# Eight-core transformer stack: the orders of all engines set anew, two constants issued by another queue, ScalarE's function table loaded ahead of a transfer

## The chip, the cores and the metric

The kernel runs on the 8 NeuronCores of one Trainium2 chip. Every core takes 2 of the 16 sequences and runs the same program on them, with all weights loaded by each core for itself. There is no exchange between cores. The metric is the device time in microseconds of the slowest core. Engines are named as in the profile: PE (TensorE), DVE (VectorE), ACT (ScalarE), POOL (GpSimd), SP (SyncE, which only issues transfers here).

## The reference

Four layers, each a cross attention and a feed-forward part, each added to `x` of shape 16 x 128 x 256 behind a layer norm. Cut to the part in which the change begins, and the frame:

```python
def _L0_xattn_ref(ref_feat, sup_feat, W_fc, b_fc, W_q, b_q, W_k, b_k, W_v, b_v):
    sup = jax.nn.relu(sup_feat @ W_fc.T + b_fc)      # from the context
    ref = jax.nn.relu(ref_feat @ W_fc.T + b_fc)      # from the normalised x
    q = (ref @ W_q.T + b_q).reshape(bs, N1, 16, 16)
    k = (sup @ W_k.T + b_k).reshape(bs, -1, 16, 16)
    p = softmax(einsum('bqhd,bkhd->bhqk', q, k) / 4)
    ...                                              # values are W_v of sup
    return ref + attn

x = x + _L0_xattn_ref(_layernorm(x), ctx_2048, ...)
x = x + _L0_ffn_ref(_layernorm(x), ...)     # gate per token, the best of 8 picked, rank-8 update
x = x + _L1_xattn_ref(_layernorm(x), ctx_2048, itok, ...)  # 16 heads, latent keys, rotary, window mask
x = x + _L1_ffn_ref(_layernorm(x), ...)     # latent attention, then a mixture of 1 + 7 experts
x = x + _L2_xattn_ref(_layernorm(x), ctx_2048, mask0)      # one head
x = x + _L2_ffn_ref(_layernorm(x), ...)     # binarised weight
x = x + _L3_xattn_ref(_layernorm(x), ctx_2048, ctx_2048, mask1, ...)  # 32 heads in 8 groups
x = x + _L3_ffn_ref(_layernorm(x), ...)     # ternarised weights, squared ReLU
```

## The kernel before

Each core holds its two sequences as two streams, 0 and 1, of 128 tokens on 128 partitions. Each layer is cut into steps, such as `('0 k', 0)`: layer 0, keys, stream 0, or `('1f s', 1, 0)`: scores of layer 1's second attention, stream 1, head group 0. Steps that begin with `prep` are work on weights or on the context alone. For each of PE, DVE, ACT and POOL a list (`PE_ORDER`, `DVE_ORDER`, `ACT_ORDER`, `POOL_ORDER`), written out by hand or by a program, sets the order in which that engine issues its part of the steps; a step name thus stands in several lists. Engines run their lists in order, and hand over by semaphores. PE writes its results to two rings of PSUM banks, 4 small (`general_psum`) and 2 large ones (`score_psum`); the order of `PE_ORDER` gives the banks out in turn, and each is free once the engine that reads it is done. A softmax in layers 1 and 3 is a chain: PE scores, DVE scaling and mask and row maximum (lines 756 and 761), POOL subtraction of the maximum (line 501), PE transposes (line 1078), ACT exponential (line 610), PE averages of the values.

`WARM` is a table of matmuls of ones with ones that PE issues ahead of a step, as padding, and that nobody reads. At the start they stand ahead of the first transpose (14) and ahead of `0 sup` of stream 0 (8). In the profile each of these matmuls is two records.

The transfers of the first microseconds stand in two queues. SP issues `x` and the transposed context `cxT` of stream 0, then both of stream 1, then `rows`, the mask inputs of both streams and the weights in the order of their use. ACT issues, ahead of all its arithmetic, the identity, the first projection's weights (`fc`), the weights of keys, queries and values of layer 0, and the constants `const` (rotary tables, indices) and `constb` (identity and causal mask in bf16). The first function that ACT computes makes it load its function table; no other table is loaded later.

Steps that the prediction names: `0 sup` and `0 ref` are the first projection of context and of `x` (line 1085), `0 k` the keys (line 1085, from `tB`, with `w`), `prep sel` a preparation that POOL makes of `w0f` and PE sums (lines 465 and 1147), `masks` POOL's eight instructions for the masks (lines 475 to 482), `prep sums` the sums of absolute values of `w3f` (ACT, line 559), `prep 3` the ternarisation of `w3f` (DVE, lines 828 and 829, once for each of two matrices), `prep signs` (ACT, line 570), `prep ln1` (ACT, line 576), `prep ln2` (ACT, lines 583 and 585), `prep 2` (ACT, line 564, and DVE), `1 av` the averages of layer 1 (DVE, lines 974 and 976), `prep cx` the sum over a context (line 1101).

## Time and profile before

| | us |
|---|---|
| runs shown | 198.99 and 211.36, median 205.17 |
| the profiled execution | 195.15 |
| its span, slowest core (5) | 193.4 |
| spans of the 8 cores | 191.3 to 193.4 |
| PE busy | 181.1 (94%) |
| DVE busy | 134.8 (70%) |
| ACT busy | 80.1 (41%) |
| POOL busy | 60.5 (31%) |

The span runs from the first to the last instruction of a core. Busy shares are means over stages with different limits; PE's share holds the padding too (15.8 us in `general_psum` and 3.2 us in `score_psum`, line 1115). The granted clock of PE is 1.000 for all cores but one (0.999). Of the span, 57% of the chain that ended last lies on PE and 18% on DVE.

### The profile page before, as it was taken

The page shows a single profiled execution, that of the slowest core. Times are in us where ns is not written, and L with a number is a line of the kernel's source. Part 1 is how long each engine was busy: PE and PEld are TensorE (multiplying, and loading weights), DVE is VectorE, ACT ScalarE, POOL GpSimd, SP SyncE. Part 2 cuts the span into 40 slices and gives each one's busy share as a digit, 9 for nine tenths or more (in the row PEclk, how much of TensorE's full clock was granted, in tenths as well). Part 3 has the DMA queues.
Part 4 walks back from the last instruction along what each step waited for, and adds up shares of the span by engine and source line. Part 5 has one row for each costly group of instructions (what it writes and reads, how often), then busy time and mean ns, then how long its engine had stood idle before and what let it go on. Part 6 is the DMA issues. An engine that isn't in the chain of part 4 may idle for free.

```text
span 193.4 us, 3961 instructions; the slowest of 8 cores (191.3 to 193.4 us)
## 1 busy us (share of the span) xinstructions
PE 181.1 (94%) x1490; PEld 145.0 (75%) x1490; DVE 134.8 (70%) x309; ACT 80.1 (41%) x182; POOL 60.5 (31%) x83
## 2 busy tenths in 40 slices
PE   7689999989999998999979899999999999999894
PEld 7688798956679997898768765547988666587793
DVE  1029978899997899853899426579457799962432
ACT  0333386563579244421334661421542225464220
POOL 5010492209100723400135621010114577770200
PEclk9999999999999999999999999999999999999999
DMA  6885999999810000000000000000000000000001
GB/s 93 205 247 164 313 284 404 281 333 324 287 49 3 3 0 0 3 0 0 5 0 0 0 3 0 0 0 0 3 2 0 2 3 0 0 3 3 0 0 54
DMA packets 4738, 14.86 MB, mean 77 GB/s; under 512 B 1040, under 2 KB 2832, under 8 KB 4208
## 3 DMA queue, kind: packets, MB, share of 16 engines
q1 hardware_dynamic: 3712, 13.15, 21.3%
q10 hardware_dynamic: 1008, 1.46, 3.8%
q8 instruction: 12, 0.20, 0.5%
q14 instruction: 6, 0.05, 0.1%
HBM read 14.35 MB, written 0.26 MB: 76 GB/s over the span
## 4 chain that ended last, share of the span: by engine, by line
PE 57%; DVE 18%; issue 11%; POOL 6%; DMA 5%; ACT 1%; SPq 0%; DVEq 0%; POOLq 0%
PE general_psum L1078 11%; PE general_psum L1093 10%; PE score_psum L1093 8%; DMA x_in<-in_x 5%; DVE shifted L756 5%; PE general_psum L1402 4%; DVE peak L761 3%; PE general_psum L1314 3%; PE score_psum L1085 2%; PE general_psum L1328 2%; PE score_psum L1262 2%; POOL shifted L501 2%; PE score_psum L1181 2%; PE general_psum L1375 2%; PE score_psum L1382 2%
## 5 line engine op out<-in xcount | busy, mean ns | idle before, releaser
L501 POOL TENSOR_TENSOR shifted<-shifted,peak 128x1024 f32<-128x1024 f32 x16 | 31.1, 1943 | 35.2 <-DVE peak L761 35.2
L610 ACT ACTIVATE probs<-general_psum 128x512 f32<-128x512 f32 (+1 forms) x42 | 22.2, 580 | 25.3 <-PE general_psum L1078 25.1
L451 POOL TENSOR_TENSOR rstd<-var_eps,minus_half 128x1 f32<-128x1 f32 (+1 forms) x18 | 10.3, 574 | 68.9 <-DVE var_eps L718 60.3
L1078 PE MATMUL general_psum<-ident,shifted 128*128 128x128 f32 x178 | 23.9, 276 | 0.8 <-POOL shifted L501 0.6
L1078 PEld LDWEIGHTS general_psum<-ident,shifted 128*128 128x128 f32 x178 | 19.6, 141 | 6.2 <-issue 5.6
L761 DVE TENSOR_REDUCE peak<-shifted 128x8 f32<-128x1024 f32 x16 | 19.5, 1220 | 0.6
L1115 PE MATMUL general_psum<-ones 128*128 128x128 f32 x108 | 15.8, 299 | 1.0 <-POOL ones L435 1.0
L756 DVE SCALAR_TENSOR_TENSOR shifted<-score_psum,rstd,mask 128x1024 f32<-128x1024 f32 x12 | 15.3, 1278 | 1.5 <-PE score_psum L1262 1.4
L1115 PEld LDWEIGHTS general_psum<-ones 128*128 128x128 f32 x108 | 14.4, 211 | 2.3 <-issue 1.3
L1093 PE MATMUL score_psum<-wm,zT 128*128 128x512 f32 x32 | 14.5, 595 | 0.0
L526 ACT ACTIVATE zT<-general_psum 128x256 f32<-128x256 f32 x20 | 7.7, 385 | 14.0 <-PE general_psum L1078 11.9
L526 ACT ACTIVATE big<-general_psum 128x512 f32<-128x512 f32 x16 | 8.9, 596 | 8.4 <-PE general_psum L1078 8.4
L1328 PE MATMUL general_psum<-probs,values 128*32 128x128 f32 x256 | 9.7, 277 | 0.8 <-ACT probs L610 0.6
L1093 PEld LDWEIGHTS score_psum<-wm,zT 128*128 128x128 f32 x32 | 5.8, 190 | 5.8 <-issue 5.7
L1328 PEld LDWEIGHTS general_psum<-probs,values 128*32 128x32 f32 x256 | 6.3, 109 | 3.9 <-issue 2.3
L1078 PE MATMUL general_psum<-ident,big 128*128 128x128 f32 x48 | 7.4, 277 | 1.9 <-DVE big L988 1.0
L1078 PEld LDWEIGHTS general_psum<-ident,big 128*128 128x128 f32 x48 | 5.5, 141 | 4.1 <-issue 2.5
L713 DVE BATCH_NORM_STATS2 stats<-x_in 128x6 f32<-128x256 f32 x2 | 0.9, 428 | 9.5 <-DMA x_in<-in_x 9.5
L526 ACT ACTIVATE narrow_out<-general_psum 128x512 f32<-128x512 f32 x8 | 4.8, 598 | 6.6 <-PE general_psum L1328 6.6
L1314 PE MATMUL general_psum<-values,probs 128*128 128x65 f32 x64 | 7.4, 274 | 0.0
L799 DVE RECIPROCAL inverse<-general_psum 128x16 f32<-128x16 f32 x8 | 2.0, 255 | 7.6 <-PE general_psum L1078 7.6
L1314 PEld LDWEIGHTS general_psum<-values,probs 128*128 128x128 f32 x64 | 7.3, 192 | 0.0
(252 smaller groups left out, 385.9 us busy)
## 6 DMA issues: line engine op xcount, KB each, us to landing
wm<-in_wm SPq DMA_DIRECT2D x1, 3072.0 KB, 33.7
w1o<-in_w1o SPq DMA_DIRECT2D x1, 2560.0 KB, 22.7
w1q<-in_w1q SPq DMA_DIRECT2D x1, 1280.0 KB, 16.3
w3f<-in_w3f SPq DMA_DIRECT2D x1, 1280.0 KB, 15.7
w1f<-in_w1f SPq DMA_DIRECT2D x1, 842.0 KB, 24.5
w<-in_w ACTq DMA_DIRECT2D x3, 256.0 KB, 10.5
w<-in_w SPq DMA_DIRECT2D x1, 704.0 KB, 34.3
rows<-in_rows SPq DMA_DIRECT2D x1, 652.0 KB, 12.1
```

The lines of the kernel that those rows point to most:

```text
L451: G.tensor_tensor(rstd[s][:, 0:n], var_eps[s][:, 0:n], minus_half[:, 0:n], ALU.pow).then_inc(power_out[s], 1)
L501: G.tensor_tensor(out, out, spread(peak[s][:, at:at + GROUP], P), ALU.subtract).then_inc(shift_ready[s], 1)
L526: S.activation(out, source(bank), ACT.Copy).then_inc(emptied(*job), 1)
L610: S.activation(probs_of(s, layer, g, a)[:, 0:n], bank[:, 0:n], ACT.Exp, scale=EXP_SCALE[layer])\
L756: V.scalar_tensor_tensor(out=out, in0=heads(bank[:, :], n), scalar=scaled(s, layer), in1=repeat(mask, n), op0=ALU.mult, op1=ALU.add)\
L761: ins = V.tensor_reduce(top, out, X_AXIS, ALU.max)
L1078: ins = T.transpose(bank[:, b * P:b * P + P], source[:, b * P:b * P + P], ident)
L1093: ins = T.matmul(out, actT[:, b * P:b * P + P], w[:, b * cols + at:b * cols + at + wide], start=(b == 0), stop=(b == n - 1))
L1115: T.matmul(bank[:, 0:P], ones[:, :], ones[:, :], start=True, stop=True)
L1314: ins = T.matmul(bank[:, i * wide:(i + 1) * wide], held[:, i * P:i * P + P], value[:, 0:wide], start=True, stop=True)
L1328: ins = T.matmul(bank[SLOT * row:SLOT * (row + 1), at * P:(at + 1) * P], values[s][:, v * SLOT:(v + 1) * SLOT], probs_of(s, layer, g, n // ...
L1402: ins = T.matmul(bank[:, 0:WIDTH], big[s][:, at:at + P], w_out[:, pair * WIDTH:(pair + 1) * WIDTH], start=(pair == 0), stop=(pair == H1 // ...
```

## The change

Four things. (1) On ACT's queue the transfers of `const` and `constb` go; SP issues them, behind the mask inputs and ahead of `w0f` and all later weights. (2) Ahead of the issue of layer 0's value weights, ACT waits for the ones and copies one column of them to a tile `table_first` that nobody reads; the compiler puts the load of the function table ahead of that copy, and so ahead of that issue. (3) The padding ahead of `0 sup` of stream 0 is 3 matmuls, not 8. (4) The four order lists are set anew; they hold the same steps. In PE's list `0 k` of stream 0 stands ahead of `0 sup` of stream 1.

```diff
 PE_ORDER = [
-    ('0 zT', 0), ('0 sup', 0), ('0 ref', 0), ('0 sup', 1), ('0 k', 0), ('0 q', 0), ('0 k', 1), ('0 zT', 1), ('0 s', 0, 0),
...
+    ('0 zT', 0), ('0 sup', 0), ('0 ref', 0), ('0 k', 0), ('0 sup', 1), ('0 q', 0), ('0 k', 1), ('0 zT', 1), ('0 s', 0, 0),
...
-WARM = {('0 zT', 0): 14, ('0 sup', 0): 8, ('prep out', 0): 7, ('1f kq', 1): 4, ('1f qk', 1): 2, ('1f s', 1, 0): 2,
+WARM = {('0 zT', 0): 14, ('0 sup', 0): 3, ('prep out', 0): 7, ('1f kq', 1): 4, ('1f qk', 1): 2, ('1f s', 1, 0): 2,
...
+        table_first = sb("table_first", 1)
...
+            for name, tile in (("const", const), ("constb", constb)):
+                sp.dma_start(tile[:, :], A[name]).then_inc(loaded[name], 16)
             for name, tile in (("w0f", w0f), ("w1k", w1k), ("w1", w1), ("w1q", w1q), ("w3f", w3f), ("w1o", w1o), ("w1f", w1f), ("wm", wm)):
                 sp.dma_start(tile[:, :], A[name]).then_inc(loaded[name], 16)
...
+                if name == "w0v":
+                    act.wait_ge(ones_ready, 1)
+                    S.activation(table_first[:, :], ones[:, 0:1], ACT.Copy)
                 act.dma_start(w0[:, part], A["w0"][:, part]).then_inc(loaded[name], 16)
-            for name, tile in (("const", const), ("constb", constb)):
-                act.dma_start(tile[:, :], A[name]).then_inc(loaded[name], 16)
             act.wait_ge(memsets_done, 1)
```

Line numbers of the changed kernel are up to 4 higher. The other moves that the prediction speaks of: on PE, `1 k` of stream 1 ahead of that of stream 0, `prep sums` and `0f sel` of stream 1 ahead of `0f onehot` of stream 0, `prep cx` of stream 1 and `3 v` of stream 1 as told there; on POOL, `0 ref rows` of stream 1 ahead of `0f ask` of stream 0, and `masks` of stream 0 behind it; on ACT, `prep sums` ahead of `0f gate` of stream 0.

PE at the start, before and now (`cxT` the context, `zT` the turned `x`, `tB` the projected context, `tA` the projected `x`):

```order
L1115 MATMUL general_psum<-ones 128x128 x14
L1078 MATMUL general_psum<-ident,z 128x128 x2
L1115 MATMUL general_psum<-ones 128x128 x8
L1085 MATMUL general_psum<-cxT,w 128x128 x4
L1085 MATMUL general_psum<-zT,w 128x128 x4
L1085 MATMUL general_psum<-cxT,w 128x128 x4
L1085 MATMUL general_psum<-tB,w 128x128 x4
```

```order
L1119 MATMUL general_psum<-ones 128x128 x14
L1082 MATMUL general_psum<-ident,z 128x128 x2
L1119 MATMUL general_psum<-ones 128x128 x3
L1089 MATMUL general_psum<-cxT,w 128x128 x4
L1089 MATMUL general_psum<-zT,w 128x128 x4
L1089 MATMUL general_psum<-tB,w 128x128 x4
L1089 MATMUL general_psum<-cxT,w 128x128 x4
```

The group on `tB` (the keys of stream 0) has changed places with the second group on `cxT`, and the padding is shorter.

DVE from the rotation of stream 1's queries to the third group of layer 1's scores, before and now (the pass over `w3f` is `prep 3`, `shifted<-score_psum,rstd,mask` begins a group of scores):

```order
L787 TENSOR_TENSOR shifted<-score_psum,const 128x1024
L787 TENSOR_TENSOR probs<-score_psum,const 128x16x32 x2
L966 TENSOR_TENSOR shifted<-shifted,probs 128x1024
L756 SCALAR_TENSOR_TENSOR shifted<-score_psum,rstd,mask 128x1024
L761 TENSOR_REDUCE peak<-shifted 128x8
L756 SCALAR_TENSOR_TENSOR shifted<-score_psum,rstd,mask 128x1024
L761 TENSOR_REDUCE peak<-shifted 128x8
L828 TENSOR_SCALAR w1q<-w3f,ternary 128x1280
L829 SCALAR_TENSOR_TENSOR w3f<-w3f,ternary,w1q 128x1280
L756 SCALAR_TENSOR_TENSOR shifted<-score_psum,rstd,mask 128x1024
```

```order
L832 TENSOR_SCALAR w1q<-w3f,ternary 128x1280
L833 SCALAR_TENSOR_TENSOR w3f<-w3f,ternary,w1q 128x1280
L791 TENSOR_TENSOR shifted<-score_psum,const 128x1024
L791 TENSOR_TENSOR probs<-score_psum,const 128x16x32 x2
L970 TENSOR_TENSOR shifted<-shifted,probs 128x1024
L760 SCALAR_TENSOR_TENSOR shifted<-score_psum,rstd,mask 128x1024
L765 TENSOR_REDUCE peak<-shifted 128x8
L760 SCALAR_TENSOR_TENSOR shifted<-score_psum,rstd,mask 128x1024
L765 TENSOR_REDUCE peak<-shifted 128x8
L857 SCALAR_TENSOR_TENSOR w1f<-general_psum,w1f 128x256 x2
L760 SCALAR_TENSOR_TENSOR shifted<-score_psum,rstd,mask 128x1024
```

The pass over `w3f` has gone ahead of the rotation, and the small step on `w1f` (`prep sums1f`), ahead of that rotation before, stands where the pass was.

ACT from the second stream's compressed queries to layer 1's first exponentials, before and now (`w1q<-w3f` is `prep signs`, `w1f 128x128 x4` is `prep ln1`, the two on `wm` are `prep ln2`, `w2f,alpha` is `prep 2`, `big` takes the turned queries of both streams, `values` those of `1 kv`):

```order
L526 ACTIVATE qcT<-general_psum 96x128
L570 ACTIVATE w1q<-w3f 128x1280
L526 ACTIVATE big<-general_psum 128x512 x4
L583 ACTIVATE w1f<-w1f 128x8
L585 ACTIVATE wm<-wm,w1f 128x2048
L583 ACTIVATE w1f<-w1f 128x8
L585 ACTIVATE wm<-wm,w1f 128x2048
L526 ACTIVATE big<-general_psum 128x512 x4
L526 ACTIVATE values<-general_psum 128x64
L610 ACTIVATE probs<-general_psum 128x512 x4
```

```order
L574 ACTIVATE w1q<-w3f 128x1280
L580 ACTIVATE w1f<-w1f 128x128 x4
L530 ACTIVATE big<-general_psum 128x512 x4
L530 ACTIVATE values<-general_psum 128x64
L530 ACTIVATE big<-general_psum 128x512 x2
L587 ACTIVATE w1f<-w1f 128x8
L589 ACTIVATE wm<-wm,w1f 128x2048
L587 ACTIVATE w1f<-w1f 128x8
L589 ACTIVATE wm<-wm,w1f 128x2048
L568 ACTIVATE w2f,alpha<-w2f_rows 128x256 x2
L614 ACTIVATE probs<-general_psum 128x512 x6
```

The four scalings of `w1f` now stand between the sign pass and the turned queries, and the long scalings of `wm` and `prep 2` stand behind all copies of queries, directly ahead of the exponentials.

## Rows read from the trace of the kernel before

**Rows 1.** The view of the cores: span and mean granted clock of three of the eight cores.

```profile
core 1: 191.3 us, clock 1.000
...
core 5: 193.4 us, clock 1.000
...
core 7: 192.4 us, clock 1.000
```

**Rows 2.** Busy time of the engines in three stretches, core 5, with granted clock and DMA.

```profile
13.00:35.00 22.00, 21.82 (x226) 18.45 (x224) 18.01 (x35) 11.10 (x30) 8.73 (x19) 1.00 0.88 279
...
35.00:45.00 10.00, 9.20 (x77) 7.54 (x78) 8.90 (x41) 5.84 (x15) 2.29 (x5) 1.00 1.02 325
...
63.00:77.00 14.00, 12.73 (x147) 11.79 (x144) 13.22 (x17) 4.95 (x12) 6.79 (x4) 1.00 0.01 1
```

**Rows 3.** Timeline of core 5, TensorE, 0 to 24 us: start, duration, what, idle before.

```profile
5.97 1.95 PE L1115 MATMUL general_psum<-ones 128*128 128x128 f32 x16
...
9.63 1.16 PE L1085 MATMUL general_psum<-cxT,w 128*128 128x128 f32 x8 [1.72 <-DMA w<-in_w]
...
12.36 1.13 PE L1085 MATMUL general_psum<-cxT,w 128*128 128x128 f32 x8 [0.67 <-DMA cxT<-in_ctxT]
...
13.32 1.06 PE L1085 MATMUL general_psum<-tB,w 128*128 128x128 f32 x8
...
16.31 1.16 PE L1135 MATMUL score_psum<-big,zT 32*128 32x256 f32 x16
```

**Rows 4.** Timeline of core 1, 6 to 9.5 us: ScalarE's table load, TensorE.

```profile
6.53 1.28 ACT L526 ACT_TABLE_LOAD   x1 [6.53 <-PE general_psum L1078]
...
8.07 1.06 PE L1085 MATMUL general_psum<-cxT,w 128*128 128x128 f32 x8
```

**Rows 5.** Timelines of core 0 (first row) and core 7 (second row), TensorE.

```profile
1.01 6.29 PE L1115 MATMUL general_psum<-ones 128*128 128x128 f32 x28 [1.01 <-POOL ones L435]
...
15.30 1.16 PE L1135 MATMUL score_psum<-big,zT 32*128 32x256 f32 x16
```

**Rows 6.** The DMA view, issues: KB each, median us from issue to landing.

```profile
w<-in_w ACTq DMA_DIRECT2D x3, 256.0 KB, 10.5
...
w0f<-in_w0f SPq DMA_DIRECT2D x1, 272.0 KB, 12.3
...
const<-in_const ACTq DMA_DIRECT2D x1, 270.0 KB, 12.5
```

**Rows 7.** Timeline of core 5, GpSimd and TensorE's use of its products, 20 to 31 us.

```profile
21.79 0.29 POOL L465 TENSOR_TENSOR sel_prod<-w0f 128x64 f32<-128x64 f32 x1 [8.80 <-DMA w0f<-in_w0f]
...
25.34 0.63 PE L1147 MATMUL general_psum<-sel_prod,ones 128*128 128x136 f32 x4
...
30.77 0.57 POOL L451 TENSOR_TENSOR rstd<-var_eps,minus_half 128x1 f32<-128x1 f32 x1 [1.67 <-DVE var_eps L718]
```

**Rows 8.** Timeline of core 5, ScalarE, 34 to 70 us.

```profile
36.48 1.27 ACT L559 ACTIVATE w_out<-w3f 128x1280 f32<-128x1280 f32 x1
...
49.68 1.27 ACT L576 ACTIVATE w1f<-w1f 128x128 f32<-128x128 f32 x4
...
53.73 1.26 ACT L570 ACTIVATE w1q<-w3f 128x1280 bf16<-128x1280 f32 x1
...
57.78 2.00 ACT L585 ACTIVATE wm<-wm,w1f 128x2048 f32<-128x2048 f32 x1
...
68.59 1.80 ACT L610 ACTIVATE probs<-general_psum 128x512 f32<-128x512 f32 x3 [4.49 <-PE general_psum L1078]
```

**Rows 9.** Timeline of core 5, VectorE's two long ternary instructions.

```profile
48.60 1.62 DVE L829 SCALAR_TENSOR_TENSOR w3f<-w3f,ternary,w1q 128x1280 f32<-128x1280 f32 x1
...
67.21 3.07 DVE L829 SCALAR_TENSOR_TENSOR w3f<-w3f,ternary,w1q 128x1280 f32<-128x1280 f32 x1
```

**Rows 10.** Waits of TensorE, 55 to 77 us: total, times, longest.

```profile
PE general_psum L1078 <- DVE big L976: 0.9, 2, 0.5
```

**Rows 11.** Timeline of core 5, TensorE: the sum over the second context.

```profile
137.31 0.61 PE L1101 MATMUL general_psum<-cxT,ones 128*128 128x128 f32 x4
```

More of the change, by code:

```diff
@@ L85 @@
 PE_ORDER = [
[5 rows of a table removed]
-    ('prep sums',), ('0f sel', 1), ('1 zT', 0), ('prep out', 0), ('prep out', 1), ('0f onehot', 1), ('1 qc', 0),
[16 rows of a table removed]
[22 rows of a table added]
 ]
@@ L112 @@
     ('0 ask', 0), ('0 z', 0), ('0 ask', 1), ('0 z', 1), ('0 k', 0), ('0 k', 1), ('0 s', 0, 0), ('0 s', 0, 1),
[13 rows of a table removed]
[12 rows of a table added]
+    ('store', 0), ('store', 1),
 ]
 ACT_ORDER = [
[7 rows of a table removed]
[7 rows of a table added]
     ('1f kq', 0), ('1 o', 1), ('1f rows', 0), ('1f qk', 0), ('1f zT', 1), ('1f kq', 1), ('1f rows', 1), ('1f qk', 1),
[2 rows of a table removed]
[2 rows of a table added]
     ('1f gu', 0, 0), ('1f gu', 0, 1), ('1f m', 0, 0), ('1f router', 1), ('1f gu', 1, 0), ('1f m', 0, 1), ('1f gu', 1, 1),
     ('1f m', 1, 0), ('2 zT', 0), ('1f m', 1, 1), ('3 k', 1), ('2 t', 0, 0), ('3 k', 0), ('2 zT', 1), ('2f zT', 0),
[4 rows of a table removed]
[4 rows of a table added]
 ]
 POOL_ORDER = [
[L150 to L151 removed]
+    ('0 ask', 0), ('0 ask', 1), ('prep sel',), ('0 ref rows', 0), ('0 ref rows', 1), ('0f ask', 0), ('masks', 0),
+    ('0f ask', 1), ('1 ask', 1), ('1 ask', 0), ('masks', 1), ('1 shift', 0, 0), ('1 shift', 0, 1), ('1 shift', 1, 0),
     ('1 shift', 1, 1), ('1f ask', 0), ('1f ask', 1), ('1f shift', 0, 0), ('1f shift', 0, 1), ('1f shift', 1, 0),
     ('1f shift', 1, 1), ('1f res', 0), ('1f h ask', 0), ('1f res', 1), ('1f h ask', 1), ('2 ask', 0), ('2 ask', 1),
[2 rows of a table removed]
[2 rows of a table added]
     ('3 shift', 1, 2), ('3 shift', 1, 3), ('3f ask', 1), ('3f ask', 0),
```

2 lines of the change are left out of this document (removed), and 96 rows, old and new, of tables (ACT_ORDER, DVE_ORDER, PE_ORDER, POOL_ORDER).

## The prediction

> **What bounds the kernel now.** I read the per-core list first. The slowest core, 5, takes 193.4 us, core 7 takes 192.4 and core 1 191.3 [rows 1]. The profiled execution took 195.15 us, so 1.75 us lie around the span. All sums below are made against that execution. The two runs shown beside it took 198.99 and 211.36 (median 205.17), 2 and 8% above it, so the level of a run varies more than anything this change can do. A difference of about 2% is also what a measurement of this kernel can tell from no change.
>
> Next come busy times by stretch [rows 2]. From 13 us on TensorE is hardly idle: 9.20 of 10.00 us busy between 35 and 45, 12.73 of 14.00 between 63 and 77. So reordering can win little but the holes, plus the shift of everything if the start is earlier. That a start shift is handed through is seen between cores. The first score matmul of core 5 comes at 16.31 us, on core 7 at 15.30 [rows 3, 5]. These starts differ by 1.0 us and the spans by 1.0 [rows 1].
>
> The timeline of the start then shows what holds core 5. TensorE ends its padding matmuls (16 records from 5.97, 1.95 us), sits idle for 1.72 us until the first weights (`fc`) land at 9.6, does the support and reference projections of stream 0, and idles 0.67 us until the second context (`cxT` of stream 1) lands at 12.3 [rows 3]. On core 1 it is another chain: the first weights are there already, and the first projection follows the padding at 8.07 [rows 4]. The function table of ScalarE, loaded from 6.53 for 1.28 us, ends only 0.26 us before that, and the copy that the reference projection needs stands behind it.
>
> **The start: keys ahead of the second context.** The keys of stream 0 (`0 k`, one group of 8 records; such groups follow each other by 0.96 us [rows 3]) move ahead of the group that waits for `cxT`. On core 5 they fill the gap: 0.67 us at most, if the key weights are there at 11.6. They are the next transfer behind `fc` on their queue, and before they were needed only at 13.3; that they have landed by then is all the trace shows here. Landing a quarter to one microsecond later than 11.6 would eat that much. I take 0.7 us, with 0 and 0.9 (the whole group out of the way, idle included) as ends. On core 7 there is no such gap behind its first projection, and it gains nothing, but it has 1.0 us to spare.
>
> **The start: padding and table.** The padding ahead of `0 sup` falls from 8 matmuls to 3: 10 records fewer at 1.95 / 16 = 0.12 us, 1.2 us. The table load of 1.28 us leaves the path between the transpose and its copy, because it now stands ahead of the value weights' issue, about 2.6 to 3.9 us, where ScalarE has nothing else. On core 1 both together take up to 1.1 us from the start, since each alone would leave the other. On core 5 they are worth nothing: it waits for `fc` in both kernels. The slowest core sets the time, so the sum has 0 for this part; were the bound on the slowest core like that of core 1, it would be 1.1. The value weights are issued some 1.5 us later. They are first used behind the first scores at 16.31 [rows 3], and loads of their kind took 10.5 us at the median [rows 6]: issued near 4.1 they are there at 14.6, so I cost it at nothing.
>
> **The two constants on the other queue.** SyncE now issues `const` (270 KB) and the smaller `constb` ahead of `w0f` (272 KB) and all weights behind it; the bytes of both queues together stay the same. `w0f` landed 12.3 us behind its issue [rows 6], so it is the transfer and not the issue that counts. It can land at the same time, if the two queues share a rate, or later by the time of as many bytes as its own: 0 and about 1.2 us are the two ends (both constants over the 279 GB/s that moved between 13 and 35 us [rows 2]). GpSimd gets `w0f` at 21.79 and its six steps of up to 0.29 us are through by 23.2; TensorE uses their products at 25.34 [rows 7]: about 2.2 us of slack, 1.5 with the earlier start. That covers it, narrowly, so 0, with 0.5 us as the far end. GpSimd's masks of stream 0 move from ahead of the power step at 30.77 to behind it; GpSimd was free 1.67 us before that step on core 5 [rows 7], so nothing is gained there on this core.
>
> **35 to 48 us.** The second stream's keys, the weight sums and the second selection come ahead of the first one-hot step. There are 0.80 us of holes to fill in TensorE [rows 2]. Against that, ScalarE's exponential of gate 0 now stands behind both sums of absolute values (the first 1.27 us, from 36.48 [rows 8]). That delays VectorE's pick of stream 0 by 1 to 2 us, and the one-hot transpose with it, but TensorE has the other work in front of it. I take 0.4, half of the holes; the ends are 0.8 and a loss of 0.5.
>
> **63 to 77 us.** The second ternary pass over `w3f` (`prep 3`, 1) leaves its place between the second and third group of layer 1's scores. There its longer half (`L829`) took 3.07 us, beside one of GpSimd's subtractions (`L501`). In the first pass, beside small GpSimd work, the same instruction took 1.62 [rows 9]. It goes ahead of the rotation of stream 1, while GpSimd has no subtraction to do. VectorE thus gets 3.07 - 1.62 = 1.45 us back, and the averages of the values no longer stand behind it. TensorE waited for those averages twice, 0.9 us in all [rows 10], and that goes. What comes late next is ScalarE: its sign pass and scaling (1.26 + 1.27 us) now stand ahead of the copy of the turned queries of stream 0 , and the two `wm` scalings (2.00 us each) and `prep 2` stand directly ahead of the first exponentials, which started at 68.59 after 4.49 us without work [rows 8]. So ScalarE was free from 64.1; with 4.0 us of scalings, some 0.6 for their small parts and about 1 for `prep 2` behind that it is ready at 69.7, up to 1.1 us later than before. Half of the 0.9 is given back: 0.4, with ends of 1.3 (all holes in the stretch, 14.00 - 12.73 [rows 2]) and a loss of 0.8.
>
> **Later.** The sum over the second context (`prep cx`, 1, at 137.31, 0.61 us with its overlap [rows 11], some 0.4 without) leaves the place right ahead of layer 2's first scores, where ScalarE's copy was almost ready, for a place at 114.6 that `3 v`, 1 vacates; `3 v` goes into the latency-bound stretch ahead of layer 3's scores, where padding stands now. That is worth 0.2, with ends 0 and 0.5. The swaps in layer 1f and in the last averages exchange equal work; I cost them at 0, hidden behind VectorE, which is busy there without a hole.
>
> **Sum.** 0.7 + 0 + 0 + 0.4 + 0.4 + 0.2 = 1.7 us less: 195.15 - 1.7 = 193.45, say 193.5 us. With all good ends it is 0.9 + 0.8 + 1.3 + 0.5 = 3.5: 191.7. With all bad ends it is 0 + 0.5 + 0.5 + 0.8 lost: 197.0.
>
> **Rivals.** *Given back* (195.2): ScalarE is the one that everything waits for around 57 and 69 us, both later by 0.7 or more, and the start and the hole filling are absorbed there. For it speaks that three pieces of preparation (1.26, 1.27 and over 4 us) were moved directly ahead of steps TensorE needs; against it, ScalarE had 4.49 us of idle time ahead of 68.59 [rows 8].
>
 With 3 padding matmuls TensorE has been idle from about 6.8 to 9.6 on core 5 instead of 1.72 us. If the clock falls, the six groups up to the first scores (48 records) cost 4.8 us more, of which the wait for `cxT` hides a little: 195.15 - 1.7 + 4.5 = 198. It decides from an idle stretch longer than the 1.72 us that the trace shows without a fall. The Trainium skill (TensorE: Matmul & The Clock Gate, What's actually happening) says that the lower level is the default and that idling brings it back; by that rule alone the shorter padding speaks against the change. No row here shows a fall.
>
> *The loads behind the constants* (196): `w0f` comes over 1.5 us later, and with it the projected constants and the gate; each further microsecond is paid in full, about 0.8 net. *More than forecast* (191.5): the slowest core happens to be one like core 1, or the good ends hold. *The change does not move the start*: if the key weights land after `cxT`, 194.2.
>
> **Chances.** Forecast, with the unmoved start in it, 0.48 (its own range 192 to 195); given back 0.17; clock 0.07; loads 0.08; more 0.20. The range has to hold the loads, the clock and the better case, and also that the better of the two runs shown was 2% above the profiled one without any change and their median 5%: 198 x 1.02 = 202, and 205.17 - 1.7 = 203.5. I give 190.5 to 203.5. Faster by over 2% needs nearly 4 us: 0.17, most of the better case. Slower by over 2%: the clock and half of the loads, 0.12. Within 2%: 0.71.
>
> **What would show it.** In the trace of the changed kernel on its slowest core: the keys' matmuls between the reference projection and the second support projection, without a wait of TensorE for `cxT` over 0.2 us; the first scores near 15.6; no granted clock under 1 past the start; GpSimd's wait for `w0f` ending before 23; the second `L829` near 1.6 us instead of 3.07; no wait for the averages in 70 to 77; and ScalarE's first exponentials of layer 1 not later than 69. I am wrong if the first weights land at other times than before (the transfers of two cores seem to share a rate, as their landings differ from core to core), or if a wait that the new orders make on ScalarE is worth over 1 us.

## The result

The changed kernel takes 193.9 us (median of 11 runs, 192.84 to 197.07). Its profiled execution takes 194.21, where that of before took 195.15. The ratio to the kernel before is 0.9875, 95% interval 0.9829 to 0.9921: a gain of 0.8 to 1.7%, clear of noise and under 2%. The kernel before had a median of 206.14 beside it (10 runs, 195.66 to 219.25), but every ratio leaves out the executions in which some cores stayed at 0.82 to 0.92 of the clock and those more than 1.5% above the fastest of the same kernel, and no trace and no count of falls below takes cores in that state; medians hold all runs. On another chip the changed kernel, run again (`a_again` below), had a median of 194.23 and a ratio of 0.9774, 0.9721 to 0.9827. So the gain is 1.3% in one set of runs and 2.3% in the other.

Profile after, the view of the cores, which answers to [rows 1]:

```profile
core 1: 188.7 us, clock 1.000
...
core 3: 191.2 us, clock 1.000
...
core 5: 190.6 us, clock 0.999
...
core 7: 192.4 us, clock 0.991
```

The slowest core is another one, 7, and it is alone with a clock under 1: 192.4 against 193.4 us, a gain of 1.0. Core 5, the slowest before, gained 2.8.

I divide each span at the first score matmul of layer 0 (`score_psum<-big,zT`). What follows it took 177.06 us on core 5 before (193.37 - 16.31 [rows 1, 3]) and takes 174.97 on core 7 now (192.43 - 17.46); it lies between 174.94 and 175.17 on all eight cores, and lay between 177.03 and 177.56. **The orders behind the start bring 2.1 us, on every core.** The rest is the start. TensorE on core 7 of the changed kernel, 5 to 18 us (start, duration, what, idle before):

```profile
9.86 2.07 PE L1089 MATMUL general_psum<-cxT,w 128*128 128x128 f32 x8 [1.99 <-DMA w<-in_w]
11.73 1.80 PE L1089 MATMUL general_psum<-zT,w 128*128 128x128 f32 x8
...
17.46 0.73 PE L1139 MATMUL score_psum<-big,zT 32*128 32x256 f32 x8
```

The first two groups took 2.07 and 1.80 us, where they take 1.16 and 1.06 [rows 3]; from the first projection to the first scores it is 7.60 us, and 6.10 on a core without a fall or a wait (5.67 on such a core before; `a_keysback` below shows where the 0.42 comes from). The clock, in the same core's stretches (columns as in [rows 2]):

```profile
0.00:8.00 8.00, 6.86 (x36) 6.67 (x36) 1.17 (x4) 1.87 (x3) 2.65 (x18) 1.00 0.72 123
8.00:14.00 6.00, 4.14 (x22) 4.14 (x23) 1.18 (x4) 1.00 (x4) 0.55 (x1) 0.72 0.78 231
14.00:20.00 6.00, 6.00 (x58) 5.34 (x58) 3.91 (x10) 2.08 (x7) 0.00 (x0) 1.00 0.69 179
```

The granted clock is 0.72 between 8 and 14 us: the lower level, 1.2 GHz, for some 3 us behind 1.99 us without work. That is a fall, and it cost 1.5 us. Core 3 waited longer (2.39 us) and did not fall; its first scores came at 16.22. Core 5, same view, answering to [rows 3]:

```profile
8.76 1.16 PE L1089 MATMUL general_psum<-cxT,w 128*128 128x128 f32 x8 [1.23 <-DMA w<-in_w]
9.75 1.06 PE L1089 MATMUL general_psum<-zT,w 128*128 128x128 f32 x8
11.45 1.16 PE L1089 MATMUL general_psum<-tB,w 128*128 128x128 f32 x8 [0.64 <-DMA w<-in_w]
...
15.64 1.16 PE L1139 MATMUL score_psum<-big,zT 32*128 32x256 f32 x16
```

The wait for `cxT` is gone, and a wait for the key weights of about the same length (0.64 for 0.67) stands in its place. The first scores come 0.67 earlier only because the first weights landed 0.87 earlier (8.76 for 9.63); from the first projection to the first scores this core takes 6.88 us, where it took 6.68 before.

In the middle, the stretches of core 5 that answer to [rows 2]:

```profile
35.00:45.00 10.00, 8.97 (x73) 6.97 (x74) 8.71 (x40) 4.82 (x14) 0.97 (x3) 1.00 1.01 318
63.00:77.00 14.00, 13.83 (x146) 13.31 (x146) 11.50 (x22) 9.74 (x17) 7.12 (x4) 1.00 0.01 1
```

TensorE's idle time in 63 to 77 fell from 1.27 to 0.17 us. VectorE, same core, against [rows 9]: the second ternary pass, then the first and the fourth scaling of layer 1's scores and the first average.

```profile
54.74 1.55 DVE L833 SCALAR_TENSOR_TENSOR w3f<-w3f,ternary,w1q 128x1280 f32<-128x1280 f32 x1
...
59.92 1.28 DVE L760 SCALAR_TENSOR_TENSOR shifted<-score_psum,rstd,mask 128x1024 f32<-128x1024 f32 x1
...
67.92 1.27 DVE L760 SCALAR_TENSOR_TENSOR shifted<-score_psum,rstd,mask 128x1024 f32<-128x1024 f32 x1
...
70.57 0.42 DVE L980 TENSOR_TENSOR big<-general_psum,inverse 128x256 f32<-128x256 f32 x1
```

The pass takes 1.55 instead of 3.07 us. What I had overlooked is the fourth scaling at 67.92, ahead of the averages at 70.57; before, the averages came first. ScalarE, same core, against [rows 8]:

```profile
62.87 2.00 ACT L589 ACTIVATE wm<-wm,w1f 128x2048 f32<-128x2048 f32 x1
64.96 1.99 ACT L589 ACTIVATE wm<-wm,w1f 128x2048 f32<-128x2048 f32 x1
...
67.65 2.04 ACT L614 ACTIVATE probs<-general_psum 128x512 f32<-128x512 f32 x4
```

The first exponentials start 52.01 us behind the first scores, 52.28 before (68.59 - 16.31): ScalarE gave nothing back. And `w0f`, against [rows 7], same core:

```profile
21.80 0.29 POOL L468 TENSOR_TENSOR sel_prod<-w0f 128x64 f32<-128x64 f32 x1 [9.11 <-DMA w0f<-in_w0f]
...
24.67 0.63 PE L1151 MATMUL general_psum<-sel_prod,ones 128*128 128x136 f32 x4
```

### The profile page after: what moved, and what is told of

The parts are those of the page before. It is cut to its first block, busy times and chain, and to the rows that moved or that the text cites. A ratio compares the mean times of both kernels' runs of the same rounds, so it can differ in the third digit from the quotient of the medians.

```text
span 192.4 us, 3944 instructions; the slowest of 8 cores (187.8 to 192.4 us)
## 1 busy us (share of the span) xinstructions
PE 181.9 (95%) x1480; PEld 146.4 (76%) x1480; DVE 131.7 (68%) x309; ACT 79.9 (42%) x183; POOL 61.9 (32%) x83
## 4 chain that ended last, share of the span: by engine, by line
PE 61%; issue 13%; DVE 10%; POOL 7%; DMA 5%; ACT 1%; SPq 0%; DVEq 0%; POOLq 0%
PE general_psum L1082 12%; PE general_psum L1097 9%; PE score_psum L1097 8%; DMA x_in<-in_x 5%; PE general_psum L1318 4%; PE score_psum L1266 4%; PE general_psum L1406 4%; DVE shifted L760 3%; PE score_psum L1089 2%; PE general_psum L1332 2%; POOL shifted L504 2%; PE score_psum L1185 2%; PE score_psum L1386 2%; PE general_psum L1379 2%; PE general_psum L1119 2%
## 5 line engine op out<-in xcount | busy, mean ns | idle before, releaser
L504 POOL TENSOR_TENSOR shifted<-shifted,peak 128x1024 f32<-128x1024 f32 x16 | 30.3, 1897 | 20.3 <-DVE peak L765 20.3
L742 DVE TENSOR_TENSOR x<-x,general_psum 128x256 f32<-128x256 f32 x6 | 2.5, 422 | 8.7 <-PE general_psum L1406 4.8
L1406 PE MATMUL general_psum<-w_out,big 128*128 128x256 f32 x32 | 7.3, 381 | 0.1
L1097 PE MATMUL general_psum<-wm,big 128*128 128x256 f32 x32 | 7.2, 379 | 0.0
```

The source lines that it names most:

```text
L504: G.tensor_tensor(out, out, spread(peak[s][:, at:at + GROUP], P), ALU.subtract).then_inc(shift_ready[s], 1)
L1097: ins = T.matmul(out, actT[:, b * P:b * P + P], w[:, b * cols + at:b * cols + at + wide], start=(b == 0), stop=(b == n - 1))
L1406: ins = T.matmul(bank[:, 0:WIDTH], big[s][:, at:at + P], w_out[:, pair * WIDTH:(pair + 1) * WIDTH], start=(pair == 0), stop=(pair == H1 // ...
```

## Experiments: which orders bring the 2.1 us

"Stretch" is the time from the first scores of layer 0 to the end of the span, on a core with neither a fall nor a wait for `w0f`; "s1" is the time from the same point to the first scaling of layer 1's scores.

| kernel | s1 | stretch |
|---|---|---|
| before | 44.52 | 177.06 |
| `a_oldorders`: all of the change but the orders | 44.56 | 177.06 |
| `b_prep3`: only the pass moved | 45.54 | 177.43 |
| `b_front`: new orders up to layer 1's scores | 44.94 | 177.48 |
| `b_back`: new orders behind, pass in its old place | 44.51 | 177.71 |
| `o_prep3back`: all new orders, pass in its old place | 43.64 | 177.46 |
| `b_back3`: new orders behind, pass moved | 45.56 | 176.36 |
| `o_sums1f`: all new orders, the sum over `w1f` ahead of the scores | 44.91 | 175.92 |
| `b_orders`: all new orders, nothing else | 44.27 | 175.05 |
| after | 44.28 | 174.98 |

**b_orders**, the kernel before with after's four lists:

> The kernel before with only the four order lists of the changed one: padding 8, function table loaded at its old place, constants on ScalarE's queue. Theory 1 (the new orders bring all of the gain behind the first scores): from the first scores to the end of the span 175.0 us on every core, as in the changed kernel, against 177.1 before; time 0.98 to 0.99 of before. Theory 2 (the early table load or the constants on the other queue bring part of it): over 175.6. At the start the keys stand ahead of the second support projection, so the first scores come 0.3 to 0.7 us earlier on a core that waits for the second context, and not earlier on one that doesn't.

Ratio 0.9872 (0.9816 to 0.9927), median 194.04: all of the gain, by the orders alone. Theory 1. One core fell at the start, although it had 8 padding matmuls, so a fall there does not need the shorter padding. TensorE, core 7:

```profile
9.78 1.16 PE L1085 MATMUL general_psum<-cxT,w 128*128 128x128 f32 x8 [1.94 <-DMA w<-in_w]
10.78 1.82 PE L1085 MATMUL general_psum<-zT,w 128*128 128x128 f32 x8
```

**a_oldorders**, the changed kernel with before's four lists:

> The changed kernel with the order lists of before: what is left of the change is the padding of 3, the early table load and the constants on the other queue. Theory 1 (these three touch the start alone): from the first scores to the end 177.1 us, as before; the cores with early weights start up to 1.1 us earlier; those with late ones start no earlier, and 0.8 to 1.3 us later where TensorE's clock falls. The slowest core is then no faster than before: ratio to before 0.995 to 1.01. Theory 2 (the constants' new queue or the free ScalarE helps later work): under 176.6 from the first scores to the end.

Ratio 0.997 (0.9901 to 1.0039), stretch 177.06: theory 1. Its earliest first scores are at 13.33, against 13.74 before, and the slowest core decides.

**b_prep3**, one step moved on VectorE:

```diff
-    ('prep sums1f',), ('1 q', 1), ('1 s', 0, 0), ('1 s', 0, 1), ('prep 3', 1), ('1 s', 1, 0), ('1 av', 0, 0),
+    ('prep sums1f',), ('prep 3', 1), ('1 q', 1), ('1 s', 0, 0), ('1 s', 0, 1), ('1 s', 1, 0), ('1 av', 0, 0),
```

> The kernel before with one step of VectorE moved: the second ternary pass over w3f stands ahead of the rotation of stream 1's queries, as in the changed kernel, instead of between the second and third group of layer 1's scores. All else is as before. Theory 1 (this move alone brings the larger part of the 2.1 us that the stretch behind the first scores got shorter): the long instruction takes 1.6 instead of 3.07 us, TensorE's waits for the averages (0.9 us in all) go, and the stretch from the first scores to the end is 175.9 to 176.4 us instead of 177.1. Theory 2 (it is turned into a wait of the same size ahead of the rotation, since VectorE is the later engine there, and the gain comes from the other moves): 176.8 to 177.3.

177.43: theory 2, and 0.4 worse than before. The long instruction did shrink to 1.55, but TensorE waits for the rotation behind it. The rows are VectorE's and TensorE's, core 5:

```profile
56.85 1.55 DVE L829 SCALAR_TENSOR_TENSOR w3f<-w3f,ternary,w1q 128x1280 f32<-128x1280 f32 x1
58.44 1.22 DVE L787 TENSOR_TENSOR shifted<-score_psum,const 128x1024 f32<-128x1024 f32 x1
```

```profile
62.26 1.06 PE L1078 MATMUL general_psum<-ident,shifted 128*128 128x128 f32 x8 [1.32 <-DVE shifted L966]
```

One of the two waits for averages is gone, and the other is still there:

```profile
75.43 0.63 PE L1078 MATMUL general_psum<-ident,big 128*128 128x128 f32 x4 [0.38 <-DVE big L976]
```

So 0.9 us of waits became 0.38, and 1.32 of wait for the rotation came in. The prediction had counted the first and not the second.

**o_prep3back**, the reverse: all new orders, and this step back between the second and third group of scores.

> The kernel before with all four new order lists but one step: VectorE's second ternary pass over w3f stands between the second and third group of layer 1's scores again. The move of this step alone, in the kernel before, left the stretch from the first scores to the end at 177.45 us instead of 177.1, so alone it was worth nothing. Theory 1 (it is worth something only with the other moves): 175.9 to 176.8 us here, against 175.0 with it moved, and the long instruction takes over 2.5 us. Theory 2 (the other moves bring the gain whatever its place): 174.8 to 175.5.

177.46 on core 2: more than theory 1 allowed, so the pass in its old place takes away all 2.1 us and 0.3 more (one execution). Core 2, a timeline of VectorE, GpSimd and TensorE:

```profile
64.70 3.07 DVE L829 SCALAR_TENSOR_TENSOR w3f<-w3f,ternary,w1q 128x1280 f32<-128x1280 f32 x1
...
71.08 1.90 POOL L501 TENSOR_TENSOR shifted<-shifted,peak 128x1024 f32<-128x1024 f32 x1 [4.67 <-DVE peak L761]
...
74.05 1.20 PE L1078 MATMUL general_psum<-ident,shifted 128*128 128x128 f32 x8 [1.26 <-DVE big L976]
```

TensorE waits 1.26 us for the third group's transposes. On four of the eight cores (0, 4, 5, 6) the clock fell behind that wait, which cost 1.2 us more (stretch 178.6 to 178.8 on those without a wait for `w0f`).

**b_front** and **b_back** cut the lists at layer 1's first scores. `b_front` has the new lists up to there, `b_back` from there, with the pass and `prep 2` in their old places.

> The kernel before with the four new order lists up to layer 1's first scores, and the old order for every step behind them; the ternary pass over w3f thus stands ahead of the rotation of stream 1, and ScalarE's sign pass and scalings ahead of the exponentials. Theory 1 (the front brings little, as in the trace of the changed kernel layer 1's first scores come only 0.24 us earlier against the first scores of layer 0, and the gain shows behind them): from the first scores of layer 0 to the end 176.3 to 177.0 us on a core without a wait for w0f, against 177.1 before and 175.0 with all new orders. Theory 2 (the front sets all of it, since it frees VectorE of the ternary pass while GpSimd subtracts): 175.0 to 175.6.

> The kernel before with the four new order lists from layer 1's first scores to the end, and the old order ahead of them; the ternary pass over w3f and prep 2 keep their old places. Theory 1 (the gain needs the new order of the scores, maxima and averages in layer 1's attention and of the steps behind it): 175.4 to 176.2 us from the first scores of layer 0 to the end. Theory 2 (front): 176.6 to 177.1. If front and back each bring under a third of the 2.1 us, the gain lies in the two together.

Neither brings anything alone: 177.48 and 177.71 (178.7 and more on six cores of `b_back` that fell, as above). Both miss the first theory, `b_front` by 0.5 and `b_back` by 1.5, and `b_back` is worse than its second too; what holds is the last sentence, that the gain lies in the two together. But the loss of `b_front` is in part one of its seam. Its ScalarE list is new and has `1 kv` of stream 1 ahead of the copy of the turned queries (`1 qT`), while its TensorE list is old there and has `1 qT` first. So ScalarE holds that copy back, and TensorE waits 1.49 us, where it waits 0.22 in the kernel before and not at all in `b_orders`. Core 2:

```profile
62.65 0.22 ACT L526 ACTIVATE values<-general_psum 128x64 f32<-128x64 f32 x1 [5.37 <-PE general_psum L1352]
62.77 1.08 ACT L526 ACTIVATE big<-general_psum 128x512 f32<-128x512 f32 x2
64.11 0.49 PE L1262 MATMUL score_psum<-kcT,big 64*128 64x128 f32 x4 [1.49 <-ACT big L526]
```

What the new front is worth ahead of the old back without this wait was not measured.

**b_back3** is `b_back` with the pass moved:

> The kernel before with the new orders from layer 1's first scores on, and with the second ternary pass over w3f moved ahead of the rotation of stream 1; the rest of the front is in the old order. Each of these two alone gave no gain (177.45 us from the first scores to the end with the pass moved, 177.7 with the new back part, 177.1 before). Theory 1 (the gain comes from these two together: once the pass is away, the fourth group of scores and its subtraction can go ahead of the averages): 175.3 to 176.2 us. The upper end counts the 1.0 us by which the moved pass delayed layer 1's first scores with the old front. Theory 2 (the new front is needed as a third part): 176.8 or more.

176.36: a gain of 0.70, between the two theories. It has s1 at 45.56, 1.29 later than with the new front (44.27), and the stretch is 1.31 longer (176.36 for 175.05): what is missing is the front. The parts in this order are the pass alone, -0.37 (177.43), the new back behind it, +1.07 (176.36), and the new front, +1.31 (175.05).

**o_sums1f** splits that front:

> The kernel before with all four new order lists, but the small sum over w1f (prep sums1f, two instructions of VectorE, 0.75 us, and TensorE's sums ahead of them) directly ahead of layer 1's first scores instead of behind the second group. Theory 1 (VectorE is the later engine at layer 1's first scores, so what stands ahead of them there is paid in full): the first scaling of layer 1's scores comes 44.9 us behind the first scores of layer 0 instead of 44.27, and the end at 175.6 to 175.9 instead of 175.05. Theory 2 (TensorE or ScalarE sets it): 44.3 and 175.0 to 175.2.

s1 at 44.91, stretch 175.92: theory 1, at its upper end, in one execution. In s1 the sum over `w1f` behind the scores is 0.64 of the 1.29, and the rest of the front 0.65. In the stretch it is 0.87 of the 1.31, and the rest 0.44. Its price is thus more than VectorE's delay: behind the scores TensorE's own sums also fill the time in which ScalarE copies the second stream's turned queries. Taken away from there, they leave a wait that `b_orders` does not have. Core 7:

```profile
64.57 0.49 PE L1262 MATMUL score_psum<-kcT,big 64*128 64x128 f32 x4 [1.03 <-ACT big L526]
```

The traces read as follows: the pass leaves the groups of scores (VectorE and GpSimd no longer stretch each other); only then can the fourth group and its subtraction go ahead of the averages, and TensorE's transposes of the second stream fill the time in which it waited; and what the moved pass costs ahead of the scores is won back by the two parts of the front. The sizes of pass, back and front are measured; which step of the back brings its 1.07 was not tested one by one. None of `b_prep3`, `b_front` and `b_back` gains anything by itself; all together gain 2.1.

## Experiments: the start

| kernel | median, lowest to highest of its runs | cores with a fall |
|---|---|---|
| before (five sets of runs) | 197.18 to 210.79 (medians) | 66 of 404 |
| `a_oldorders`, padding 3 | 197.92, 195.06 to 218.39 | 14 of 92 |
| `b_pad14`, padding 14 | 211.18, 196.40 to 219.13 | 10 of 78 |
| after and `a_again`, padding 3 | 193.9 and 194.23, 192.78 to 197.07 | 15 of 144 |
| new orders, padding 8 (`a_pad8`, `b_orders`) | 194.89 and 194.04, 192.67 to 219.51 | 4 of 92 |
| new orders, padding 14 (`a_pad14`, twice) | 193.4 and 193.51, 193.17 to 194.10 | 0 of 80 |
| the same with the keys back (`a_keysback`) | 193.72, 193.07 to 194.28 | 0 of 40 |

A fall is counted where a core's mean clock in an execution is 0.974 to 0.992. One fall at the start cost 1.5 us on core 7 above.

**a_pad8**, the padding of before in the changed kernel:

> The changed kernel with one number altered: 8 padding matmuls ahead of the first support projection again, instead of 3. Theory 1 (the shorter padding costs a fall of TensorE's clock on the core whose first weights come late, as on core 7 of the changed kernel, where TensorE was idle for 1.99 us and the next group took 2.07 us instead of 1.16): no core shows a granted clock under 1 at the start, the first projection takes 1.16 on every core that waited for the weights, the core with the latest first scores has them at about 15.6 to 16.2 instead of 17.46, and the slowest span is 0.8 to 1.5 us shorter than 192.4. Cores whose weights are early start 1.1 us later (first scores 13.9 instead of 12.8), which costs nothing. Theory 2 (the late first scores of core 7 come from the landing of its weights alone): the latest first scores stay over 17 on a core with late weights, and the time stays at that of the changed kernel or gets worse by up to 0.5. In both theories the stretch from the first scores to the end stays at 175.0 us.

Profiled execution 193.01, no fall, latest first scores 16.11: as theory 1 has it. But `b_orders`, with the same padding, had a fall in its profiled execution, so one execution does not decide it. Over all runs it is no clear gain (median 194.89; two of its six executions had a fall).

**a_pad14** and **a_pad14_again**, beside **a_again**:

```diff
-WARM = {('0 zT', 0): 14, ('0 sup', 0): 3, ...
+WARM = {('0 zT', 0): 14, ('0 sup', 0): 14, ...
```

> The changed kernel with 14 padding matmuls ahead of the first support projection, instead of 3 (11 more, 0.24 us each: the padding then ends at about 9.7 us on every core). Theory 1 (falls of TensorE's clock ahead of the first weights cost more than a later start of the early cores): no core falls ahead of the first projection, first scores between 15.6 and 16.6 on every core, spans 190.7 to 191.6, slowest core 191.2 to 191.8, so the median is under 193.9 by 0 to 1. Theory 2 (falls come from later waits, for the second context or w0f, and the padding is only lost time): the median is 0 to 0.7 above that of the changed kernel, and clocks of 0.991 stay as frequent (in about one of ten records of a core).

> The changed kernel itself, unaltered, as the measure for the padding of 14 on the same chip. Both theories: median 193.5 to 194.5; if falls of TensorE's clock are chance events at the start, one or more of the eight cores shows a clock of 0.991 or less in about half of the executions.

> The changed kernel with 14 padding matmuls instead of 3, a second time, beside the changed kernel itself. Theory 1 (padding that covers the whole wait for the first weights removes the falls of TensorE's clock): no core under 0.995 in any execution, all times within 1 us of each other, median 193.4, and the mean of all executions 0.5 to 1 us below that of the changed kernel. Theory 2 (the first four executions without a fall were luck): falls in one of ten records of a core, median equal to the changed kernel's or 0.5 above.

No fall in ten executions, all within 1 us. TensorE, `a_pad14`, core 5: the padding runs up to the first projection.

```profile
6.72 3.29 PE L1119 MATMUL general_psum<-ones 128*128 128x128 f32 x28
9.85 1.06 PE L1089 MATMUL general_psum<-cxT,w 128*128 128x128 f32 x8
```

The spans of all cores (`a_pad14_again`) are 190.5 to 191.6; those of `a_again` go from 187.9 to 192.1. The mean of a core without a fall is 1.3 us longer (191.1 for 189.8), and the slowest core of the eight, which counts, is 0.5 to 0.7 faster in the median (193.4 and 193.51 for 193.9 and 194.23) and 2.4 to 3 us in the worst execution. Its ratio to before is 0.9764 (0.9724 to 0.9804), beside 0.9774 for `a_again`. That it is faster than the changed kernel is likely but lies inside the intervals; that it varies less is shown.

**b_pad14**: the same padding in the kernel before.

> The kernel before with 14 padding matmuls ahead of the first support projection, instead of 8; orders, queues and table as before. Theory 1 (the cover removes the falls of the clock in whatever order): cores with a clock of 0.991 or less are under one in twenty, against one in five in the kernel before, and the median is under that of before by 1 us or more, at 196 to 197. Theory 2 (the falls of the kernel before come from other places, such as the wait for w0f at 22 to 28 us, and the padding doesn't touch them): one in five or six stays, and the median is equal to that of before within 1 us.

Ratio 1.004 (0.9971 to 1.0109), falls 10 of 78: nearer to theory 2. With the old orders the falls come at other places too. Core 1 waited 2.43 us for the second context, and its clock was 0.66 between 15 and 20 us; core 2 had only short waits ahead of its fall near 42 us:

```profile
38.91 0.41 PE L1078 MATMUL general_psum<-ident,z 128*128 128x128 f32 x2 [0.42 <-DVE z L727]
...
40.27 0.27 PE L1352 MATMUL general_psum<-ident,kcT 64*128 64x64 f32 x1 [0.29 <-DVE tB L949]
...
41.97 3.11 PE L1115 MATMUL score_psum<-ones 128*128 128x128 f32 x14
```

The last row is padding at 0.22 us a record, the price of the lower level [rows 5]. In `a_oldorders`, core 3 waited 4.41 us for the second context and core 0 3.21 us for GpSimd's products of `w0f`, each with a fall behind it: the slack of about 2 us for `w0f` is sometimes used up.

**a_keysback**: `a_pad14` with the keys behind the second support projection again.

> The changed kernel with padding of 14, and the keys of stream 0 behind the second support projection again, in TensorE's order alone. Theory 1 (the keys cover the landing of the second context on the cores where it comes late): one or two of the eight cores wait for the second context, 0.3 to 2.5 us, and start that much later (first scores over 17), some with a fall of the clock; in all executions one core in ten or more shows a clock of 0.991 or less, where the padding of 14 with the keys ahead showed none, and the median is 1 to 3 us over 193.5. Theory 2 (with 14 padding matmuls the first projection ends at 11.5 or later, and the context has always landed by then): no difference, 193.3 to 193.8 and no fall.

193.72 against 193.4 and 193.51, on other chips and with ranges that overlap: theory 2 for the time. The traces tell more than the time. Two cores waited for the second context, 0.70 and 0.23 us, and with the 0.70 it is 6.61 us from the first projection to the first scores. The six cores without a wait take 5.67 or 5.68 us. With the keys ahead, `a_pad14` has no wait for the context, and takes 6.09 or 6.10 us on seven of its eight cores. Core 0, TensorE, `a_keysback` and then `a_pad14`:

```profile
10.53 1.06 PE L1089 MATMUL general_psum<-cxT,w 128*128 128x128 f32 x8
13.21 1.06 PE L1089 MATMUL general_psum<-tB,w 128*128 128x128 f32 x8
16.20 1.20 PE L1139 MATMUL score_psum<-big,zT 32*128 32x256 f32 x16
```

```profile
9.75 1.06 PE L1089 MATMUL general_psum<-cxT,w 128*128 128x128 f32 x8
11.67 1.13 PE L1089 MATMUL general_psum<-tB,w 128*128 128x128 f32 x8
15.84 1.16 PE L1139 MATMUL score_psum<-big,zT 32*128 32x256 f32 x16
```

So the keys' place costs 0.42 us on a core that would not have waited, and gave 0.5 on the one core that waited 0.70. With the keys ahead, each group of keys stands close behind ScalarE's copy of the context that it reads (10.90 to 11.52 for the first), and starts 1.03 us behind the group ahead of it, where it is 0.89 or 0.90 in `a_keysback`; the groups behind them start 0.96 and 0.97 later instead of 0.89. What the place is worth in the median, with this or less padding, is not shown.

**a_notable3**, the changed kernel without the early table load:

> The changed kernel without the copy that loads ScalarE's function table early; padding 3 as there. Theory 1 (on a core whose first weights are early, the table load of 1.28 us ends later than the padding and sets when the first projection starts): the earliest first projections at 7.7 to 8.2 instead of 6.7 to 7.7, the earliest first scores at 13.5 or later instead of 12.8; no difference on cores that wait for the weights. Theory 2 (the load lay beside other work anyway): earliest first scores at 12.7 to 13.0.

Theory 1 for the scores, not for the projection. The earliest first scores come at 13.71 (12.73 to 12.93 with the early load). The first projection starts at 7.25, 0.92 behind the transpose at 6.33; with the early load it is 0.91 as well (6.67 behind 5.76, core 6 of the changed kernel). It is the next projection that waits for ScalarE's copy. Core 2, TensorE:

```profile
7.25 1.06 PE L1086 MATMUL general_psum<-cxT,w 128*128 128x128 f32 x8
8.65 1.13 PE L1086 MATMUL general_psum<-zT,w 128*128 128x128 f32 x8 [0.35 <-ACT zT L527]
```

From the first projection to the first scores it is 6.46 us here and 6.10 with the early load. So the load is worth 0.36; the rest of the 0.8 to 1.0 is `x`, which landed later in this execution (4.21 for 3.63).

**a_constact3**, the changed kernel with the constants on ScalarE's queue:

> The changed kernel with const and constb issued by ScalarE again, behind the value weights. Theory 1 (the bytes of both queues share a rate, and the queue doesn't matter): w0f reaches GpSimd between 18.7 and 23.2 us on all cores, as in the runs of either kind, and the stretch from the first scores to the end stays at 175.0. Theory 2 (w0f no longer waits behind both constants): it lands over 0.8 us earlier in the mean of eight cores (under 19.6; the mean in the changed kernel's trace is 20.6).

`w0f` reached GpSimd at 19.31 to 23.15, 21.26 in the mean of the cores; 20.58 with the constants ahead of it on its own queue, and 21.12 before. The cores of one execution lie up to 4 us apart, so nothing here shows that the queue matters: theory 1 for the landing. The stretch is 174.97 to 175.19 on six cores; on cores 5 and 7, where the first scores were early (13.82 and 13.48) and `w0f` came at 22.81 and 21.64, TensorE waited for its products, and it is 176.6 and 177.6, the latter with a fall of the clock.

## Why the prediction was right or wrong

Predicted 193.5, measured 193.9, inside the range and with the likeliest class (within 2%) on the first chip. But the sum came near by luck, as two errors cancel: the start was to bring 0.7 and cost 1.15 (first scores of the slowest core at 17.46 for 16.31), and what follows was to bring 1.0 and brought 2.1. Together 0.95 instead of 1.7.

- **Keys ahead of the second context, 0.7: this step failed.** On core 5 the wait for `cxT` went, as told, but the key weights were late by 0.64, which the text named as what would eat the gain and then did not subtract; first projection to first scores takes 6.88 us for 6.68. The text also had 0 as the worst of this term and for the cores without a gap, and it costs 0.42 there (`a_keysback` against `a_pad14`).
- **Padding and table, 0 on the slowest core, 1.1 on an early one: right for the early ones up to the first projection.** It starts 0.91 us behind the transpose instead of 2.01 (core 6, and core 1 before), and without the early table load 0.36 would be lost behind it. The keys' place takes 0.42 of the 1.1 back. For the slowest core the rival *slower, by TensorE's clock* came true in kind, on core 7. Its price was wrong: 4.5 us, for six groups at the lower level, when the clock was back after two groups and the cost was 1.5. Its condition was too simple as well: 2.39 us of idle time passed without a fall, 1.26 brought one on half of the cores of `o_prep3back`. The Trainium skill (TensorE: Matmul & The Clock Gate, What's actually happening) says that the lower level is the default and that activity lifts it; the trace of core 7 agrees, 0.72 behind the wait and 1.00 from 14 us on.
- **Constants on the other queue, 0: nothing speaks against it.** `w0f` landed at 20.58 in the mean, 21.12 before, and the stretch of `a_oldorders` is that of before. The slack of `w0f` was called enough, narrowly; in other executions, with the constants on either queue, some cores used it up.
- **35 to 48 us, 0.4: near in size, not by the mechanism told.** `b_prep3` against `b_front` gives 0.60 in s1 (45.54 - 44.94), and what is left behind `o_sums1f` is 0.65 in s1 and 0.44 in the stretch. The holes that were to be filled did not get smaller (1.03 for 0.80 us idle between 35 and 45): the gain shows in what VectorE had done by 60 us. That the 0.4 came near is luck in part.
- **63 to 77 us, 0.4, by "TensorE waited for those averages twice, 0.9 us in all, and that goes" and half given back by ScalarE: this step failed.** The pass moved alone is a loss of 0.4, since its 2.4 us on VectorE stand ahead of the rotation, and TensorE waits 1.32 there; only one of the two waits for averages goes, and 0.38 stays. The text looked at ScalarE for what comes late next, and it was VectorE. In the full change this is turned round by steps that the text did not price: the new back (1.07), in which the fourth group of scores stands ahead of the averages and the transposes ahead of the output, and the sum over `w1f` behind the scores (0.87). Nothing was given back by ScalarE.
- **Later, 0.2: right.** Counted from the first scores of layer 0, 1.92 us are won by the keys of layer 1f (66.65 for 68.57) and 2.08 by layer 3's scores (133.85 for 135.93): 0.16 in between. The single moves there were not tested.

The signs were looked for in the right places. The keys stood where told, `w0f` came before 23, the pass took 1.55, no wait for averages was left and the exponentials came before 69. "No granted clock under 1" failed, and "first scores near 15.6" held for core 5 and not for the slowest.

## What to carry to other kernels

Moves in a list of orders are not terms to be added: price the set, by following for each engine what stands ahead of the next step that is waited for, since here the pass alone, the front with it (and the wait of its seam) and the back alone were worth -0.4, -0.4 and -0.65 us, and all together +2.1. When lists are cut for an experiment, look for waits that only the seam makes. A step moved into a hole costs the cores that have no hole: look at both kinds. Where the slowest of eight cores counts, cover the spread of a wait, not its mean: padding that made a typical core 1.3 us slower took the falls of the clock away, and with them 2 to 3 us from the worst execution. When a long instruction leaves one place, look at the same engine at its new place first.

## What the runs showed of the hardware

A wait makes a fall of TensorE's clock possible, not certain. Ten waits for the first weights in the traces last 1.9 to 2.5 us. Those of core 7 (after, 1.99, and `b_orders`, 1.94) and core 1 (`a_notable3`, 2.34) were followed at once by a fall. Those of core 3 (after, 2.39), cores 1, 2, 4 and 6 (`a_constact3`, 1.98, 2.01, 2.37, 2.41) and cores 1 and 7 (`a_oldorders`, 2.15, 1.91) were not. Waits of 1.26 us in `o_prep3back` were followed by one on four cores of eight. I do not know what decides it.

GpSimd's masks were stretched beside VectorE's work, and VectorE's was not. The two casts took 0.65 and 0.66 us before, at 45.08 and 45.79, and on core 5 of the changed kernel

```profile
52.76 2.08 POOL L481 TENSOR_SCALAR mask<-keep_i 128x128 bf16<-128x128 uint8 x1
54.91 1.90 POOL L482 TENSOR_SCALAR mask<-pad_i 128x128 bf16<-128x128 int32 x1
```

while VectorE's addition from 52.65 on took its 1.23 and the pass 0.91 and 1.55. Of the kernel before, core 5, GpSimd's subtraction and the pass:

```profile
66.46 2.47 POOL L501 TENSOR_TENSOR shifted<-shifted,peak 128x1024 f32<-128x1024 f32 x1 [0.59 <-DVE peak L761]
```

It began ahead of the pass's longer half (67.21, 3.07 us [rows 9]), which grew most. The stretched masks cost nothing, since no engine waits for them. The Trainium skill (SBUF — State Buffer, SBUF: two separate sides) says that such a pair of instructions takes turns on a shared port, whole instruction by whole instruction, with the one that started first served first. The trace agrees: the one that started later grew, the pass at 67.21 behind the subtraction at 66.46, and the masks at 52.76 and 54.91 behind VectorE's instructions at 52.65 and 54.74.
